# Gated attention with fp32 scores, weights fetched in pieces and elsewhere, set-up put off, and two orders on TensorE changed

## The edit

Gated attention's scores become fp32 products: one transposed context tile and four copies of the transposed query, each with all but one head of every 64 rows set to zero by a 0/1 column, so that one product per half of the heads has 64 rows and 512 columns. The query's normalization and the second normalization move to GpSimd, one addition is folded into the next. The second experts' first and last weights (w11, w13) are fetched during gated attention, one expert at every third tile, instead of ahead of the combination's loads; w12 is issued piece by piece during the first experts. The first two tiles are loaded at the start of set-up; the tanh of the gates, two copies of constants and one scaling leave set-up for later stages. TensorE turns the first attention's outputs after the first half of the scores, and the router's scores come first in gated attention's step.

```diff
+    cf[:, CF_H:CF_H + 4] = p[:, None] % 64 // DH1 == np.arange(4)
...
+    def load_tile(q, i):
+        q.dma_start(xs[:, i, :], x_d[i]).then_inc(s_in[i % 2], 16)
+        q.dma_start(cx[:, i, :], ctx_d[i]).then_inc(s_in[i % 2], 16)
+        q.dma_start(mk[:, i % 2, :], mask_d[i, 0]).then_inc(s_in[i % 2], 16)
...
+                for i in range(2):
+                    load_tile(act, i)
...
-                act.wait_ge(s_gt, 4 * 16)
-                nc.scalar.activation(gts[:], gts[:], ACT.Tanh).then_inc(s_t, 1)
...
-                g.tensor_copy(tile_of[:], cf[:, CF_J:CF_J + NT].unsqueeze(2).broadcast_to([P, NT, HB]))
-                g.tensor_copy(row_of[:], cf[:, CF_IOTA:CF_IOTA + P].unsqueeze(2).broadcast_to([P, P, HB]))
...
-                v.tensor_scalar(lnsc[:], lnsc[:], gts[:, 1:2], None, ALU.mult)
...
+                    if i > 1:
+                        load_tile(sp, i)
...
+                g.tensor_copy(tile_of[:], cf[:, CF_J:CF_J + NT].unsqueeze(2).broadcast_to([P, NT, HB]))
+                g.tensor_copy(row_of[:], cf[:, CF_IOTA:CF_IOTA + P].unsqueeze(2).broadcast_to([P, P, HB]))
...
+                act.wait_ge(s_gt, 4 * 16)
+                nc.scalar.activation(gts[:], gts[:], ACT.Tanh).then_inc(s_t, 1)
...
-                skewed(B, [(1, lambda i, k, h: turn(0, i, k)), (-6, pe_score(pe, o, 0)), (-3, turn_out),
-                           (0, lambda i, k, h: first(0, i, k)), (-1, turn_m), (1, lambda i, k, h: turn(1, i, k)),
+                skewed(B, [(1, lambda i, k, h: turn(0, i, k)), (-6, pe_score(pe, o, 0)),
+                           (0, lambda i, k, h: first(0, i, k)), (-1, turn_m), (-3, turn_out), (1, lambda i, k, h: turn(1, i, k)),
...
-                    for to, frm in loads:
+                    for n, (to, frm) in enumerate(loads):
+                        sp.wait_ge(s_t, 8 * n + 3)
                         sp.dma_start(to, frm).then_inc(s_ld, 16)
...
-                sp.dma_start(w11, w11_d.rearrange("e d f -> d e f")).then_inc(s["w_in"], 16)
-                for e in range(E):
-                    sp.dma_start(w13[:, e], w13_d[e].rearrange("(c p) d -> p c d", p=P)).then_inc(s["w_in"], 16)
...
+                ch(v.tensor_scalar(lnsc[:], lnsc[:], gts[:, 1:2], None, ALU.mult))
...
+                def weights(i, k, h):
+                    if i % 3 == 0 and i // 3 < E:
+                        e = i // 3
+                        sp.dma_start(w11[:, e], w11_d[e]).then_inc(s_w11, 16)
+                        sp.dma_start(w13[:, e], w13_d[e].rearrange("(c p) d -> p c d", p=P)).then_inc(s_w11, 16)
+                skewed(B, [(-4, sp_xn(sp, o, 1)), (-4, weights)])
...
-                def keys(i, k, h):
-                    wait(g, s["qk_t"], 2 * i - 2)
-                    r = kr[:].rearrange("p (h d) -> p h d", d=DH1)
-                    ch = Chain(g, s["pool_step"], i, 3)
-                    ch(g.tensor_copy(kx[:, k, :, 0:DH1], c(i)))
-                    ch(g.tensor_tensor(r, c(i), kx[:, k, :, 0:DH1], ALU.subtract))
-                    ch(g.tensor_copy(kx[:, k, :, DH1:2 * DH1], r))
-                    ch.end()
-                    g.tensor_tensor(kx[:, k, :, 2 * DH1:3 * DH1], r, kx[:, k, :, DH1:2 * DH1], ALU.subtract).then_inc(s["k_parts"], 1)
...
+                def query(i, k, h):
+                    wait(g, s["qk_t"], i - 1)
+                    g.tensor_scalar(qn[:, k, :], xs[:, i, :], mvx[:, i, 0:1], mvx[:, i, 1:2], ALU.subtract, ALU.mult).then_inc(s["q_ready"], 1)
...
+                def norm2(i, k, h):
                     g.wait_ge(s["var2"], i + 1)
                     g.tensor_tensor(rsb[:, k, :], mvb[:, k, 1:2], half[:], ALU.pow).then_inc(s["rstd2"], 1)
-                skewed(B, [(2, keys), (0, values), (-3, root2), (-2, root1)])
+                    wait(g, o["stored"][k], 16 * h)
+                    wait(g, o["xn_t"], i - 1)
+                    g.wait_ge(s["rstd2"], i + 1)
+                    g.tensor_scalar(o["xn"][:, k, :], xs[:, i, :], mvb[:, k, 0:1], rsb[:, k, :], ALU.subtract, ALU.mult).then_inc(o["xn_ready"], 1)
+                skewed(B, [(2, query), (0, values), (-4, norm2), (-2, root1)])
...
-                def query(i, k, h):
-                    wait(v, s["qk_t"], 2 * i - 2)
-                    mo = mvx[:, bass.ds(i, 1), :].rearrange("p a n -> p (a n)")
-                    q = qn[:].rearrange("p (h d) -> p h d", d=DH1)
-                    r = qr[:].rearrange("p (h d) -> p h d", d=DH1)
-                    spread = lambda x, n: x.unsqueeze(2).broadcast_to([P, NH1, n, DH1])
-                    ch = Chain(v, s["q_step"], i, 4)
-                    yield from ch.step(v.tensor_scalar(qn[:], xs[:, bass.ds(i, 1), :].rearrange("p a d -> p (a d)"), mo[:, 0:1], mo[:, 1:2],
-                                       ALU.subtract, ALU.mult))
-                    yield from ch.step(v.tensor_copy(qx[:, k, :, 0:3 * DH1].rearrange("p h (n d) -> p h n d", n=3), spread(q, 3)))
-                    yield from ch.step(v.tensor_tensor(r, q, qx[:, k, :, 0:DH1], ALU.subtract))
-                    yield from ch.step(v.tensor_copy(qx[:, k, :, 3 * DH1:5 * DH1].rearrange("p h (n d) -> p h n d", n=2), spread(r, 2)))
-                    ch.end()
-                    v.tensor_tensor(qx[:, k, :, 5 * DH1:], r, qx[:, k, :, 3 * DH1:4 * DH1], ALU.subtract).then_inc(s["qx_ready"], 1)
...
-                    yield from ch.step(v.tensor_scalar(hn[:], hh[:, k].rearrange("p h d -> p (h d)"), mv[:, k, 0:1], rs[:, k, :], ALU.subtract, ALU.mult))
-                    yield from ch.step(v.tensor_tensor(hn[:], hn[:], lnsc[:], ALU.mult))
-                    yield from ch.step(v.tensor_tensor(xv, xv, hn[:], ALU.add))
-                    yield from ch.step(v.bn_stats(st6b[:], xv))
+                    ch = Chain(v, s["x_step"], i, 4)
+                    yield from ch.step(v.scalar_tensor_tensor(hn[:], hh[:, k].rearrange("p h d -> p (h d)"), mv[:, k, 0:1], lnsc[:], ALU.subtract, ALU.mult))
+                    yield from ch.step(v.scalar_tensor_tensor(xs[:, i, :], hn[:], rs[:, k, :], xs[:, i, :], ALU.mult, ALU.add))
+                    yield from ch.step(v.bn_stats(st6b[:], xs[:, i, :]))
+                    wait(v, s["rstd2"], i - 1)
+                    wait(v, o["xn_ready"], i - 1)
...
+                skewed(B, [(-6, dve_top(v, o)), [(0, products), (-2, divide), (-3, add)]])
...
-                def operand(n, i, k):
-                    act.wait_ge(s["qk_t"], 2 * i + n + 1)
-                    wait(act, s["s_done"], 2 * i - 6)
-                    nc.scalar.activation((qT, kT)[n][:, k].rearrange("p a b -> p (a b)"), pqk[0:QR, :], ACT.Copy).then_inc(s["qk_ready"], 1)
+                def operands(i, k, h):
+
+                    act.wait_ge(s["qk_t"], i + 1)
+                    wait(act, s["s_done"], 2 * i - 2)
+                    nc.scalar.activation(kT[:, k % 2, :], pqk[:, P:2 * P], ACT.Copy)
+                    for t in range(4):
+                        last = nc.scalar.activation(qM[:, k % 2, t, :], pqk[:, 0:P], ACT.Copy, scale=cf[:, CF_H + t:CF_H + t + 1])
+                    last.then_inc(s["qk_ready"], 1)
...
-                def repeats(i, k, h):
-
-                    act.wait_ge(s["k_parts"], i + 1)
-                    nc.scalar.activation(kx[:, k % 2, :, 3 * DH1:5 * DH1], kx[:, k % 2, :, 0:2 * DH1], ACT.Copy)
-                    nc.scalar.activation(kx[:, k % 2, :, 5 * DH1:], kx[:, k % 2, :, 0:DH1], ACT.Copy).then_inc(s["kx_ready"], 1)
-                skewed(B, [(0, decays), (1, lambda i, k, h: operand(0, i, k)), (-1, weighted), (-5, act_xnT(act, o)),
-                                (1, lambda i, k, h: operand(1, i, k)), (2, repeats)], slots=4)
+                skewed(B, [(0, decays), (-1, weighted), (-5, act_xnT(act, o)), (1, operands)], slots=4)
...
-                def turn(n, i, k):
-                    pe.wait_ge(s["qx_ready" if n == 0 else "kx_ready"], i + 1)
-                    wait(pe, s["qk_ready"], 2 * i + n)
-                    x = (qx, kx)[n]
-                    for hd in range(NH1):
-                        last = nc.tensor.transpose(pqk[0:QR, hd * P:(hd + 1) * P], x[:, k % 2, hd, :], identb)
-                    last.then_inc(s["qk_t"], 1)
+                def turn(i, k, h):
+                    pe.wait_ge(s["q_ready"], i + 1)
+                    wait(pe, s["qk_ready"], i)
+                    nc.tensor.transpose(pqk[:, P:2 * P], cx[:, i, :], ident)
+                    nc.tensor.transpose(pqk[:, 0:P], qn[:, k % 2, :], ident).then_inc(s["qk_t"], 1)
 
                 def scores(i, k, h):
-                    pe.wait_ge(s["qk_ready"], 2 * i + 2)
+
+                    pe.wait_ge(s["qk_ready"], i + 1)
                     for r in range(2):
                         wait(pe, s["C_ready"], 2 * i + r - 1)
-                        for t in range(4):
-                            last = mm(pq[r][:, t * P:(t + 1) * P], kT[:, k, 2 * t + r, :], qT[:, k, 2 * t + r, :], start=True, stop=True)
-                        last.then_inc(s["s_done"], 1)
```

(96 more changed lines are left out.)

9 lines of the change are left out of this document (removed).

## The program it belongs to

```python
x = x + tanh(g_xattn[0]) * attention(layernorm(x), ctx, ctx, mask)   # 16 heads of 8
x = x + tanh(g_ffn[0])   * experts0(layernorm(x))                    # top 2 of 8, one hidden layer of 512, relu
x = x + tanh(g_xattn[1]) * mlstm(layernorm(x), ctx, ctx, gates)      # 8 heads of 16, below
x = x + tanh(g_ffn[1])   * experts1(layernorm(x))                    # top 2 of 8, two hidden layers of 512, gelu
...
# mlstm, called gated attention here: for every sequence and head
log_D = where(tril, cs[s] - cs[t], -inf) + ig[t]          # cs: running sum of log_sigmoid(forget gate)
D = exp(log_D - max_t(log_D))
C = (q @ k.T / sqrt(16)) * D
h = C / (max(abs(C.sum(-1)), exp(-max_log_D)) + 1e-6) @ v
out = layernorm(h) * ln_scale
```

## The kernel as it stood

| what | value |
|---|---|
| time, median of 3 | 1290.28 us (1290.15 to 1294.24) |
| the profiled execution: its time, its span | 1293.6 us, 1291.8 us |
| 32 to 290 us, first attention: busy TensorE, VectorE, ScalarE, GpSimd | 217.85, 221.00, 158.55, 100.78 of 258 us |
| 325 to 400 us, first experts' start: TensorE idle before gathered rows | 19.2 us |
| 320 to 400 us: transfer of 8 x 1024 KB of weights | 8.39 MB |
| 585 to 595 us, combination and gates: TensorE, VectorE; granted clock | 9.45, 9.61 of 10 us; 0.50 |
| 790 to 800 us, gated attention: TensorE, VectorE, ScalarE, GpSimd; granted clock | 8.25, 9.75, 7.51, 5.48 of 10 us; 1.00 |
| 650 to 775 us, gated attention: VectorE | 114.23 of 125 us |
| gated attention, means of VectorE's five query operations (L1099 to L1105) | 439, 433, 284, 283, 265 ns |
| means of its normalization L1153, of the additions L1141, L1142, L1143 | 346; 330, 272, 278 ns |
| gated attention's score products L1215 on TensorE | 16.1 us for 26 tiles |
| ScalarE there: exponentials L1169, copies L1174 and L241 | 589, 371, 278 ns |
| GpSimd there: powers L1081, L1085, copy L1077 | 550, 606, 407 ns |
| second experts, fp32 products of 128 columns L764 | 3408 instructions in 414.6 us over both expert stages |

### Its profile

The page is one execution under the profiler, slowest core; times in us unless marked ns, Lnnn a source line. Parts: engine busy times, 40 slices in busy tenths (PEclk is TensorE's granted clock), DMA queues, the critical chain, the costliest instruction groups (busy, mean ns, idle before and its releaser), DMA issues. The chain is left out here.

```text
span 1291.8 us, 31240 instructions
## 1 busy us (share of the span) xinstructions
PE 1026.4 (79%) x10505; PEld 866.7 (67%) x10505; DVE 849.8 (66%) x3215; ACT 564.3 (44%) x1445; POOL 550.8 (43%) x874
## 2 busy tenths in 40 slices
PE   2788888884578877719768888459999999999991
PEld 1455555552377776719646666339999999999991
DVE  4788888876355555529769999854555555555543
ACT  1466666652134443401257777213444444444440
POOL 3344444420167777614235555212444444444430
PEclk9899999996599999955579999658999999999996
DMA  6311111000531111152100000000000000000105
GB/s 175 82 35 35 32 35 35 22 12 9 182 130 49 49 48 50 44 162 71 33 2 13 16 14 16 15 6 20 26 26 24 26 26 26 24 26 26 26 20 201
DMA packets 65821, 60.44 MB, mean 47 GB/s; under 512 B 16352, under 2 KB 53440, under 8 KB 65664
## 3 DMA queue, kind: packets, MB, share of 16 engines
q1 hardware_dynamic: 49296, 39.79, 10.0%
q0 software_dynamic: 9088, 18.63, 5.0%
q10 hardware_dynamic: 7280, 0.03, 0.3%
HBM read 42.82 MB, written 15.60 MB: 45 GB/s over the span
## 5 line engine op out<-in xcount | busy, mean ns | idle before, releaser
L764 PE MATMUL pm_f<-in_f,w_f 128*128 128x128 f32 x3408 | 414.6, 279 | 9.5 <-ACT in_f L786 8.1
L764 PEld LDWEIGHTS pm_f<-in_f,w_f 128*128 128x128 f32 x3408 | 399.0, 195 | 15.6 <-issue 13.7
L786 ACT ACTIVATE in_f<-pm_f,b_f 128x128 f32<-128x128 f32 x852 | 243.4, 368 | 374.2 <-PE pm_f L764 372.9
L811 DVE COPY w_f<-wts 128x512 f32 (+1 forms) x355 | 212.7, 602 | 129.5 <-issue 105.3
L740 POOL DMA_INDIRECT results<-y_f,dst x142 | 144.0, 1014 | 237.1 <-DVE y_f L819 220.5
L736 POOL DMA_INDIRECT xg_f<-normed,src x142 | 171.9, 1211 | 138.1 <-issue 40.2
L774 PE MATMUL pm_f<-w_f,in_f 128*128 128x128 f32 x1136 | 152.9, 278 | 0.9 <-DVE y_f L819 0.9
L774 PEld LDWEIGHTS pm_f<-w_f,in_f 128*128 128x128 f32 x1136 | 141.0, 195 | 1.3 <-ACT in_f L786 1.3
L819 DVE TENSOR_TENSOR y_f<-pm_f,b_f 128x128 f32<-128x128 f32 x142 | 40.6, 286 | 130.6 <-PE pm_f L774 129.1
L415 DVE TENSOR_REDUCE mx<-p 128x4 f32<-128x512 f32 x128 | 82.4, 686 | 27.8 <-PE p L505 26.0
L752 PE MATMUL pt_f<-cf,xg_f 128*128 128x128 f32 x142 | 43.0, 303 | 53.7 <-DMA xg_f<-normed,src 52.5
(11 more groups left out here) (245 smaller groups left out, 1882.3 us busy)
## 6 DMA issues: line engine op xcount, KB each, us to landing
wts<-in_L_ffn_W SPq DMA_DIRECT2D x8, 1024.0 KB, 13.8
wts<-in_L_ffn_W SPq DMA_DIRECT2D x2, 2048.0 KB, 8.7
wts<-in_L_ffn_W SPq DMA_DIRECT2D x16, 256.0 KB, 6.4
normed<-xn SPq DMA_DIRECT2D x64, 64.0 KB, 1.5
yg_b<-results SPq DMA_DIRECT2D x32, 128.0 KB, 2.0
wts<-results SPq DMA_DIRECT2D x8, 512.0 KB, 6.5
xg_f<-normed,src POOLq DMA_INDIRECT x142, 3.0
results<-y_f,dst POOLq DMA_INDIRECT x142, 2.3
```

The lines of the kernel that those rows point to most:

```text
L764: last = mm(to, wb[n][:, k, c * F + f * P:c * F + (f + 1) * P], act_in[n][:, k, c * P:(c + 1) * P], start=c == 0, stop=c == chunks - 1)
L786: last = nc.scalar.activation(act_in[n + 1][:, k, f * P:(f + 1) * P], pmm[n][:, f * P:(f + 1) * P], fn, bias=bb[n][:, k, f:f + 1])
L811: v.tensor_copy(wb[n][:, k, :], frm)
```

## A guess before measuring

Five places were bound differently; TensorE was to pace gated attention, VectorE's 6.9 us a tile to floor the first attention. 27 + 17 + 15 + 5 + 1 = 65 us gave 1225, shaded to 1228 us, between 1203 and 1254.

## Timing with the edit

The edit saved 3.7% of the run time.

| what | value |
|---|---|
| time after, median of 4 | 1244.72 us (1240.56 to 1248.32) |
| time before, in the same comparison | 1290.26 us |
| ratio after to before | 0.9631, 95% interval 0.9609 to 0.9653 |
| the profiled execution: its time, its span | 1244.72 us, 1242.9 us |

A forecast was written before the change was run, and what follows sets the result against it.

The forecast's parts named there:

- five terms: Whole kernel: savings of 27 us gated attention, 17 first attention, 15 combination, 5 first experts, 1 earlier tile loads and put-off copies.
- The first attention, 17 us forecast: First attention: turning outputs later lets first scores go ahead; 17 of VectorE's 27.0 us wait before its maxima saved.
- The combination, 15 us forecast: Between first experts and gates: without 4 MB ahead of the combine loads, 15 of VectorE's 22.6 us wait saved.
- Gated attention, 27 us forecast: Gated attention: VectorE relieved, TensorE sets the pace, tile from some 5.0 to 4.2 us; 27 us saved over 32 tiles.
- the 4.2 us taken for a tile: Gated attention: tile time taken with TensorE at 4.4 or 3.6 us, ScalarE near 3.2 and GpSimd near 2.8.
- the two sizes forecast for it, 3.6 and 4.4 us: Gated attention, TensorE per tile: about 4.4 us, or 3.6 if the two 64-row products overlap.
- 1.7 us a tile in series: Gated attention, TensorE: 512-column fp32 scores estimated at 1.7 us from 128-column fp32 products of about 0.12 us per instruction.
- its better case: Gated attention, TensorE: the two 64-row score products overlap, giving 3.6 us a tile instead of about 4.4.
- 2.7 us a tile: Gated attention, VectorE: about 2.7 us stay after removing query operations (1.70), second normalization (0.35) and one addition (0.28).
- The first experts, 5 us forecast: First experts: TensorE stands 19.2 us before gathered rows while 8 MB land; pieces still delay some gathers, 5 us saved.
- Set-up, 1 us forecast: Set-up: the earlier tile loads and put-off copies give 1 us.
- The forecast way to a slower end: Gated attention: TensorE's 4.4 us and ScalarE's operand copies (2.0) in series, tile 6.4 us, 45 us lost; slower 0.03.

## Review

### Why the prediction was right, and where it was not

The kernel went from 1290.26 to 1244.72 us, by 45.5; 1228 was forecast within 1203 to 1254. Two of the five terms missed by some 9 us each, gated attention and the first experts; the others came within 2.5 us, and the range, 25 us either way, was wide enough to hold both misses. The main causes are three; the first two are shown by undoing each alone, the third by its stage's own time and by moving one piece of work in it. What the fp32 scores and the lighter VectorE each gave was not measured apart. Outputs turned after the first scores took the first attention from 287.9 to 268.7 us, and with that order undone it took 287.1. The 4 MB of weights fetched during gated attention, and no longer ahead of the combination's loads, took the combination from 82.8 to 68.0 us, and with them put back it took 82.1. Gated attention with fp32 scores and a lighter VectorE went from 171.2 to 155.6 us, with 2.4 us more on the way into it.

- *The first attention, 17 us forecast: 19.3.* The reading was that the first scores stood behind a turning that waited for VectorE, which in turn waited for the scores. VectorE's wait before its maxima fell from 27.0 to 6.8 us.
- *The combination, 15 us forecast: 14.8.* In the new place the 4 MB were free: gated attention took 155.6 us with them and 155.6 without.
- *Gated attention, 27 us forecast: 18.0 with the way in.* The step that failed is the 4.2 us taken for a tile: the tile took 4.62. (The forecast's own 5.0 and 4.2 us make 25.6 us over 32 tiles, not 27.) TensorE's share lay between the two sizes forecast for it, 3.6 and 4.4 us: it is busy 4.22 us a tile. But a busy sum is the tile's time only when nothing in the step waits for another engine's answer, and here the order itself makes such a wait: the router's rows are turned last in one step and multiplied first in the next, with ScalarE's copy between, 0.41 us each time. With the rows turned right behind the scores, and copied ahead of ScalarE's weighted sums, the tile took 4.36 us and the stage 148.9. What remains above 4.22 is a ring between two engines: 2.71 us from the products to the divided outputs on VectorE, then the turning, the scores and the next products. The ring was not in the forecast at all, and neither was the wait for the copy. The ring also explains why the other remedy, the router's score put behind the scores, made the tile 5.03 us and the kernel 1254.16: it set VectorE's argmax inside the ring.
- *Two sizes inside that step.* The fp32 scores were put at 1.7 us a tile in series; they took 1.13, since the two halves overlap, which the forecast had as its better case, at half of 1.7. With 1.13 the forecast's own terms (4.2 before, less 1.3 and 0.6, plus 0.4) add up to 3.8 us, so that TensorE's 4.22 us lies so close to the 4.2 taken is partly luck. The Trainium skill, in "TensorE: Matmul & The Clock Gate", section "The mechanism" under "Part 3: Packing small matmuls", says that products in different row groups run concurrently; the trace agrees, with four instructions of 641 ns in 1.13 us. VectorE was put at 2.7 us a tile by subtracting the means of the removed operations; it is busy 75.73 of 95 us, 3.7 us a tile. Neighbouring operations overlap in its records, so that removing 2.3 us of means took the busy time only from 4.9 us a tile (9.75 of 10 us at 5.0 a tile) to 3.7.
- *The first experts, 5 us forecast: 4.4 us lost.* The step was that weights in pieces delay a few gathers less than one block of 8 MB does. The start did become quicker (168 instructions of TensorE in 36 us, 130 before). But a block at the start lies mostly where the pipeline fills, while a 1 MB piece later meets a full one: five waits of 3.2 to 3.9 us before gathered rows. The waits of the stretch add up to little more than before (32.1 us against 30.2); with three of the five, however, the clock fell to 0.50, so that the stretch ran at 0.94 of 2.4 GHz instead of 0.98, and of this the forecast had nothing. With the eight loads issued at once, and nothing else altered, the stretch was back at 0.98, the stage took 215.7 us and the kernel 1238.98 (ratio to the kernel before 0.9555 to 0.9602, where the change has 0.9609 to 0.9653). Other traces with the pieces took 217.0 to 225.1 us, so that the pieces cost time is likely, and how much is uncertain.
- *Set-up, 1 us forecast: 0.5.* The tiles were there when the first attention began, but VectorE then waited for GpSimd's clearing of buffers; the first statistics began at 15.53 us instead of 16.07.

The forecast way to a slower end, ScalarE's operand copies in series with TensorE, did not come: the copies end at 669.76 us in one step of the trace after, and the scores that need them begin at 670.49.

### What to carry to other kernels

Before taking an engine's busy sum as the time of a pipelined step, follow what it does last in one step and first in the next: if another engine must answer in between, the wait for the answer is added to every tile (0.41 us here). Asking earlier hid it, while using the answer later did harm. Look also for the ring through two engines, and sum its parts in the timeline: it told the tile here to 0.01 us. Transfers beside a stream of small gathers were cheaper here where the stream was only filling; cut up, they put waits of over 3 us, and falls of the clock with them, into the full stream.

### What the runs showed of the hardware

A normalization of a 128x128 fp32 tile by two per-row numbers took GpSimd 0.80 us where VectorE took 0.35; it cost nothing visible here, since GpSimd was busy 59.44 of 95 us and the tile became shorter, 4.36 us, with the same work on GpSimd. The first experts' time changed from one trace to the next, 217.0 to 225.1 us with the pieces, more than any other stage whose code was the same, and the longest times came with the lowest granted clock (0.92 behind the first 36 us in the trace with 225.1 us). A single trace of it cannot show a difference of a few microseconds. After a wait of 3.17 us TensorE ran at half clock and did 25 instructions in 5 us, all of them busy, and 37 in the 5 us that followed at full clock.
